# Convolution stage of a five-layer image kernel: quarter-unit pieces in an order computed at build time, norms per half image in one step, one depthwise half on TensorE

**Trace summary.** The page is one execution under the profiler, slowest core; times in us unless marked ns, Lnnn a source line. Parts: engine busy times, 40 slices in busy tenths (PEclk is TensorE's granted clock), DMA queues, the critical chain, the costliest instruction groups (busy, mean ns, idle before and its releaser), DMA issues. The chain is left out here.

```text
span 3203.1 us, 61193 instructions
## 1 busy us (share of the span) xinstructions
PE 2654.8 (83%) x23386; PEld 1418.1 (44%) x23386; DVE 2263.0 (71%) x2827; ACT 1710.0 (53%) x2771; POOL 366.6 (11%) x454
## 2 busy tenths in 40 slices
PE   6877677763999999999999968865778799988978
PEld 2323222221455455555555535332333364467565
DVE  7856556557788888888888852228778852677686
ACT  2010101001999999999999910415545433387563
POOL 0000000000000000000000000117767751000000
PEclk9888888885999999999999988886999999977957
DMA  4212202102310101101011020469989851000002
GB/s 151 71 62 75 97 34 72 66 13 72 104 27 19 37 7 39 40 6 39 4 39 39 7 78 0 140 183 353 336 298 331 310 200 70 4 2 2 2 2 106
DMA packets 105149, 283.17 MB, mean 88 GB/s; under 512 B 12556, under 2 KB 52876, under 8 KB 100980
## 3 DMA queue, kind: packets, MB, share of 16 engines
q0 software_dynamic: 42112, 152.08, 13.3%
q1 hardware_dynamic: 43036, 106.45, 11.1%
q10 hardware_dynamic: 19744, 20.98, 1.9%
HBM read 232.11 MB, written 47.34 MB: 87 GB/s over the span
## 5 line engine op out<-in xcount | busy, mean ns | idle before, releaser
L890 ACT ACTIVATE att_exp<-att_scores,att_affine_now 128x1368 f32<-128x1368 f32 x771 | 1034.5, 1402 | 10.0 <-PE att_scores L821 8.8
L821 PE MATMUL att_scores<-att_q_stack,att_k_stack 128*32 128x456 f16 x9276 | 814.0, 358 | 25.9 <-DMA att_k_stack<-unit_parts 17.3
L855 PE MATMUL att_pv<-att_exp,att_v_stack 128*32 128x456 f32 x4608 | 720.9, 547 | 0.0
L952 DVE TENSOR_TENSOR att_exp_sum<-att_exp_sum,att_exp 128x1368 f32<-128x1368 f32 x384 | 607.9, 1583 | 19.2 <-ACT att_exp L890 1.2
L345 PE MATMUL conv_pm<-conv_points,conv_w_points 128*128 128x504 f32 (+2 forms) x928 | 432.6, 630 | 163.1 <-DVE conv_frame L506 75.5
L835 PE MATMUL att_pv<-att_exp_sum,att_pick 128*32 128x456 f32 x1158 | 538.8, 547 | 0.0
L821 PEld LDWEIGHTS att_scores<-att_q_stack,att_k_stack 128*32 128x32 f16 x9276 | 333.0, 96 | 425.5 <-ACT att_exp L890 205.4
L1708 DVE SCALAR_TENSOR_TENSOR dcn_val<-dcn_gathered,corners_weight,dcn_val 128x256 f32<-128x256 f32 x864 | 354.9, 478 | 98.1 <-ACT dcn_val L1655 93.6
L948 DVE TENSOR_TENSOR att_exp_sum<-att_exp 128x1368 f32<-128x1368 f32 x192 | 303.8, 1582 | 110.4 <-ACT att_exp L890 110.4
L345 PEld LDWEIGHTS conv_pm<-conv_points,conv_w_points 128*128 128x128 f32 x928 | 188.2, 205 | 408.4 <-issue 230.7
L1631 POOL DMA_INDIRECT dcn_gathered<-corner_table,dcn_cur_idx x288 | 297.2, 1032 | 81.1 <-issue 67.8
(11 more groups left out here) (252 smaller groups left out, 2927.1 us busy)
## 6 DMA issues: line engine op xcount, KB each, us to landing
corner_table<-off_x_turned SPq DMA_DIRECT2D x64, 256.0 KB, 3.8
conv_w_even<-in_w_v SPq DMA_DIRECT2D x12, 960.0 KB, 4.9
att_q_stack<-unit_parts SPq DMA_DIRECT2D x36, 256.0 KB, 6.0
att_k_stack<-unit_parts SPq DMA_DIRECT2D x36, 256.0 KB, 6.9
unit_parts<-conv_halves ACTq DMA_DIRECT2D x32, 256.0 KB, 2.1
conv_w_odd<-in_w_v SPq DMA_DIRECT2D x12, 640.0 KB, 6.1
conv_w_even<-in_w_k SPq DMA_DIRECT2D x12, 384.0 KB, 3.2
att_v_stack<-v_turned SPq DMA_DIRECT2D x9, 512.0 KB, 10.1
```

Of the source, the lines that this page charges most:

```text
L821: mm = pe.matmul(sc[k:k + HD, mt % 2, c, 0:QC], ks[:, s, mt * P + k:mt * P + k + HD], qs[:, s, BEGIN[nb] + c * QC:BEGIN[nb] + (c + 1) * QC ...
L855: mm = pe.matmul(pv[c * HD:(c + 1) * HD, slot, 0:QC], vs[s][:, mt, :], e[:, mt % R, c, :], start=mt == 0, stop=mt == MT - 1)
L890: act.activation(e[:, mt % R, :, :], sc[:, mt % 2, :, 0:QC], ACT.Exp, scale=rate, bias=cur[:, slot, 1:2]).then_inc(exped, 1)
L952: dve.tensor_tensor(t, t, e[:, at + k, :, :], ALU.add).then_inc(added, 1)
```

**Starting point.**

| what | value |
|---|---|
| profiled execution, its own time | 3204.91 us |
| its span | 3203.1 us |
| median of the timed runs | 3198.84 us |
| PE busy over the span | 2654.8 us (83%) |
| DVE busy over the span | 2263.0 us (71%) |
| convolution stage, from the start to the last transpose store | 0 to about 792 us |
| first attention matmul | 805.06 us |
| load of one block of raw 5x5 weights: even rows, 960 KB, issue to landing | 4.9 us |
| the same: odd rows, 640 KB | 6.1 us |

**Reference program.**

```python
xc = jnp.transpose(x, (0, 3, 1, 2))
qkv = jnp.concatenate([_conv(xc, W1, 0), _conv(xc, W3, 1), _conv(xc, W5, 2)], axis=1)
qkv = _conv(qkv, Wdw, 1, groups=3 * c)
q, k, v = jnp.split(qkv, 3, axis=1)
...
def l2n(t):
    n = jnp.sqrt(jnp.sum(t * t, axis=-1, keepdims=True))
    return t / jnp.maximum(n, 1e-12)
q, k = (l2n(q), l2n(k))
attn = jnp.einsum('bhnc,bhmc->bhnm', q, k) * temperature
...
```

**Patch.** The order is now made by a list scheduler at build time (`conv_schedule`): it holds queues of steps for TensorE and VectorE, with written-in durations and delays, and always takes the step that can start first; ties go by the order in which the step kinds are listed. TensorE's half unit is cut into four pieces. The planes are steps of the same list. Squares, sums, inverse, spread, product and the two f16 parts now work on a whole half image (2048 pixels) at once, with one store per half; the product is written in place. The q results go out through four buffers, not two. The last depthwise half (block 1 of v, lower half; `ON_TENSOR`) is nine matmuls per chunk with diagonal weights. The three small PSUM tiles become one of four banks.

```diff
-def blocks_of_work():
...
-    taps = [2, 1, 2, 1, 2, 1] + [3] * 6 + [4] * 16
...
+HALVES = (((0, 0), 0), ((1, 0), 0), ((1, 0), 1), ((0, 0), 1), ((1, 1), 0), ((1, 1), 1), ((0, 1), 0), ((0, 1), 1),
+          ((2, 0), 0), ((2, 0), 1), ((2, 1), 0), ((2, 1), 1))
+TURNS = tuple(n for n, (blk, h) in enumerate(HALVES) if blk[0] == 2)
+ON_TENSOR = len(HALVES) - 1
+PIECES = 4
+SPENT = {"piece": (2.7, 4.4), "sums": 1.2, "spread": 1.2, "turn": 4.0, "diagonal": 7.8, "planes": 7.4,
+         "weights": (1.8, 4.0), "out": (1.4, 4.2), "invert": 3.8, "unit": 2.5, "low": 2.3, "diagonals": 2.3, "tap": 2.3}
+LATE = {"out": 0.9, "sums": 2.2, "invert": 0.8, "low": 2.2, "turn": 0.8, "image": 12.0, "pe": 22.0}
+def conv_schedule():
...
+        if step == "piece":
+            u = at[0] // 2
+            keys = [("planes", units[u][1], b) for b in range(CB)] + [("weights", u, ib) for ib in range(CB)]
+            return after(*keys, *([("out", at[0] - 2)] if at[0] >= 2 else []))
...
+        if step == "weights":
+            return after(*([("piece", 2 * at[0] - 3, PIECES - 1)] if at[0] >= 2 else []))
...
+    queues = {"pe": {"sums": ..., "spread": ..., "turn": ..., "piece": ..., "diagonal": ...},
+              "dve": {"out": ..., "weights": ..., "planes": ..., "low": ..., "unit": ..., "invert": ...,
+                      "diagonals": ..., "tap": ...}}
+    while any(q for steps in queues.values() for q in steps.values()):
+        start, _, engine, step = min((max(clock[engine], ready(step, *q[0])), place, engine, step)
+                                     for engine, steps in queues.items()
+                                     for place, (step, q) in enumerate(steps.items()) if q)
+        at = queues[engine][step].pop(0)
+        clock[engine] = ended[(step, *at)] = start + spent(step, *at)
+        order.append((step, *at))
...
-        pn = n.ps("pn", [P, CH])
-        pb = n.ps("pb", [P, 2, CH])
-        pt = n.ps("pt", [P, TC, P])
+        pb = n.ps("pb", [P, TC, CH])
...
+                def sums(j):
+                    pe.wait_ge(squared, j + 1)
+                    if j:
+                        pe.wait_ge(united, j)
+                    for c in range(TC):
+                        mm = pe.matmul(pb[c * HD:(c + 1) * HD, 0, :], heads[:, :], sq[:, c * CH:(c + 1) * CH],
+                                       start=True, stop=True)
+                    mm.then_inc(summed, 1)
+
+                def spread_norms(j):
+                    pe.wait_ge(inverted, 2 * (j + 1))
+                    for c in range(TC):
+                        rows = slice(c * HD, (c + 1) * HD)
+                        mm = pe.matmul(pb[:, c, :], pick[rows, :], nrm[rows, :], start=True, stop=True)
+                    mm.then_inc(spread, 1)
+
+                def diagonal(c):
...
+                    for k, t in enumerate((4, 0, 1, 2, 3, 5, 6, 7, 8)):
...
+                        mm = pe.matmul(padded(pm[:, c // 2, c % 2, :], SIDE)[:, y0 - row:y1 - row, x0:x1], diag[:, t, :],
+                                       padded(image(HALVES[ON_TENSOR][0]), SIDE)[:, y0 + dy:y1 + dy, x0 + dx:x1 + dx],
+                                       start=k == 0, stop=k == 8)
...
-                conv_unit(0, 0)
-                conv_unit(0, 1)
-                for kind, blk, a, b, i in order:
...
+                for step, *at in order:
+                    if step == "piece":
+                        piece(*at)
...
+                def high(j, at):
+                    act.wait_ge(united, j + 1)
+                    if j:
+                        act.wait_ge(half_stored, 16 * j)
+                    act.activation(half[:, 0, :], work[:, at % 2, :], ACT.Identity).then_inc(highed, 1)
...
+                def unit_half(j, at):
...
+                    dve.scalar_tensor_tensor(out=work[:, at % 2, :], in0=work[:, at % 2, :], scalar=UNIT_SCALE,
+                                             in1=pb[:, :, :].rearrange("p c n -> p (c n)"), op0=ALU.mult,
+                                             op1=ALU.mult).then_inc(united, 1)
...
+                def diagonals():
+                    dve.wait_ge(m_done, 2 * NU - 2)
+                    for t in range(9):
+                        ins = dve.tensor_scalar(diag[:, t, :], ident[:, :], wdws[:, HALVES[ON_TENSOR][0][0] * CB + CB - 1, t:t + 1],
+                                                None, ALU.mult)
+                    ins.then_inc(diagonals_made, 1)
```

More of the change, by code:

```diff
@@ L152, in points_of @@
     return (2 * pair, 2 * pair + 1)
-def blocks_of_work():
-    q, k, v = ([(i, ob) for ob in range(CB)] for i in range(3))
-    order = []
[L158 to L174, removed]
-    taps = [2, 1, 2, 1, 2, 1] + [3] * 6 + [4] * 16
[L176 to L185, removed]
@@ new lines, with after, outs_of, ready @@
+LATE = {"out": 0.9, "sums": 2.2, "invert": 0.8, "low": 2.2, "turn": 0.8, "image": 12.0, "pe": 22.0}
+def conv_schedule():
+    k, v = ([(i, ob) for ob in range(CB)] for i in (1, 2))
+    units = [(blk, pair) for blk in k for pair in PAIRS[:3]] + [(blk, pair) for blk in v for pair in PAIRS]
+    normed = [n for n in range(len(HALVES)) if n not in TURNS]
+    ended = {}
+    for u, (blk, pair) in enumerate(units):
+        for ib in range(CB):
+            if u == 0 or not pair:
+                ended["weights", u, ib] = 0.0
+    clock = {"pe": LATE["pe"], "dve": 0.0}
+    order = []
+    def after(*keys):
+        return max([0.0] + [ended.get(key, float("inf")) for key in keys])
+    def outs_of(blk):
+        return [("out", 2 * u + h) for u, (b, pair) in enumerate(units) if b == blk for h in range(2)]
+    def ready(step, *at):
+        if step == "piece":
+            u = at[0] // 2
+            keys = [("planes", units[u][1], b) for b in range(CB)] + [("weights", u, ib) for ib in range(CB)]
+            return after(*keys, *([("out", at[0] - 2)] if at[0] >= 2 else []))
+        if step in ("sums", "turn"):
+            return after(("diagonal", TC - 1) if at[0] == ON_TENSOR else ("tap", at[0], 8)) + LATE[step]
+        if step == "spread":
+            return after(("invert", *at))
+        if step == "diagonal":
+            return after(("diagonals", 0), *outs_of(HALVES[ON_TENSOR][0]))
+        if step == "out":
+            (kind, ob), pair = units[at[0] // 2]
+            image = [("tap", HALVES.index(((1, ob), 1)), 8)] if kind == 2 and pair == PAIRS[0] else []
+            return max(after(("piece", at[0], PIECES - 1)) + LATE[step], after(*image))
+        if step == "weights":
+            return after(*([("piece", 2 * at[0] - 3, PIECES - 1)] if at[0] >= 2 else []))
+        if step == "invert":
+            return after(("sums", *at)) + LATE[step]
+        if step == "unit":
+            return after(("spread", *at))
+        if step == "low":
+            return after(("unit", *at)) + LATE[step]
+        if step == "diagonals":
+            return after(("piece", 2 * len(units) - 3, PIECES - 1))
+        if step == "tap" and at[1] == 0:
+            (kind, ob), h = HALVES[at[0]]
+            buffer = after(*([("turn" if at[0] - 2 in TURNS else "low", at[0] - 2)] if at[0] >= 2 else []))
+            if kind:
+                return max(buffer, after(*outs_of((kind, ob))))
+            image = [("tap", HALVES.index(((0, 0), 1)), 8)] if ob else [("planes", 0, b) for b in range(CB)]
+            return max(buffer, after(*image) + LATE["image"])
+        return 0.0
+    def spent(step, *at):
+        cost = SPENT[step]
+        if step == "piece":
+            return cost[units[at[0] // 2][0][0] - 1]
+        if step == "weights":
+            return cost[units[at[0]][0][0] - 1]
+        if step == "out":
+            return cost[units[at[0] // 2][1] in (2, 3)]
+        return cost
+    queues = {"pe": {"sums": [(n,) for n in normed], "spread": [(n,) for n in normed], "turn": [(n,) for n in TURNS],
+                     "piece": [(i, p) for i in range(2 * len(units)) for p in range(PIECES)],
+                     "diagonal": [(c,) for c in range(TC)]},
+              "dve": {"out": [(i,) for i in range(2 * len(units))],
+                      "weights": [(u, ib) for u, (blk, pair) in enumerate(units) if pair and u for ib in range(CB)],
+                      "planes": [(pair, b) for pair in PAIRS for b in range(CB)], "low": [(n,) for n in normed],
+                      "unit": [(n,) for n in normed], "invert": [(n,) for n in normed], "diagonals": [(0,)],
+                      "tap": [(n, t) for n in range(len(HALVES)) if n != ON_TENSOR for t in range(9)]}}
+    while any(q for steps in queues.values() for q in steps.values()):
[5 more added lines that the diff above has]
+        order.append((step, *at))
+    return units, normed, order
@@ L202, in conv_qkv @@
         plus = n.sb("plus", [P, CH])
-        unit = n.sb("unit", [P, 2, CH])
-        sq = n.sb("squares", [P, CH])
+        sq = n.sb("squares", [P, HALF])
         nrm = n.sb("norms", [P, CH])
-        half = n.sb("halves", [P, 2, 2, CH], F16)
```

(256 more changed lines are left out.)

130 lines of the change are left out of this document (39 added, 91 removed).

**Effect.** Change in run time: -5.9%.

The changed kernel took 3009.47 us (median of 4 runs, 3004.74 to 3019.04) against 3199.77 us for the kernel before (4 runs, 3197.29 to 3206.88): a ratio of 0.9406, 95% interval 0.9378 to 0.9433. The profiled execution took 3010.65 us, its span is 3008.9 us. The forecast was 3036 us, 2995 to 3090.

What follows compares the result with a forecast made beforehand. No engine is full in the convolution stage's main stretch; TensorE and VectorE wait in turns. Saving about 145 us there (670 to 525) and 18 at the end, together about 163 us, gives 3036 us, range 2995 to 3090.

Steps and rivals of the forecast that it cites:

- the main stretch: Convolution stage from 62 us to the last `out` at about 732 us: about 525 us forecast instead of 670.
- reading of the bound: Main stretch of the convolution stage: no engine full, TensorE busy 492 and VectorE 421 of 670 us, waiting in turns.
- The way to the other side: Convolution stage: fixed order misjudges weight loads and slow clock, queues stall as before; near 3215 us, chance of slower 0.02.
- mechanism: Main stretch: pieces a quarter as long, with `out` placed as soon as it can run, remove most of the alternation.
- The term for the weights: VectorE in the main stretch: 30 to 60 us added, as second weight steps wait for loads of 5 to 6 us.
- imperfect interlock and a clock that still dips: Main stretch: the allowance with which the forecast took about 525 us instead of 670.
- The six us taken off for longer norm instructions: VectorE's 421 us in the main stretch: some 6 us less for fewer, longer norm instructions.
- The end, behind the last `out`: After 732 us: last half, 1.28 + 18.66 us, moves from VectorE to TensorE; 60 us become about 42.
- Nothing after the stage changes: Kernel after the convolution stage: no change in time claimed.

**Why the prediction was right, and what it mis-sized.**

The main cause of the gain is the order. Before, TensorE and VectorE idled in turns in the convolution stage, each behind work that its queue held first: VectorE stood 93.4 us before the products of the norms, for a spread on TensorE, and stands 1.0 us now. With the old fixed order put back and everything else of the change kept, the kernel took 3163.68 us against 3009.47 us, and the stage was 156.9 us longer, of 201.7 us that the whole change took from it. Part of this may come by way of TensorE's clock, which the order changes too: the same 928 convolution records were busy 428.6 us in the old order (granted clock 0.85 in the main stretch) and 403.5 us in the new (0.93). No run separates the two.

The forecast's reading of the bound was right: neither engine was full, the two waited for each other, and a better order would remove most of that. VectorE's idle time in the main stretch, from 62 us to the last `out` (the step in which VectorE adds the convolution's products into an image), fell from 249 to 63 us at nearly the same busy time (421 and 424 us). The way to the other side that the forecast named, near 3215 us, was given without a sum and did not come: misjudged loads cost 49.1 us and not the whole gain, and the diagonals ran at a granted clock of 1.00.

Its mechanism was half right. It named two means, pieces of a quarter of a half unit and placing each `out` as soon as it can run. Only the placing counts: with the scheduler kept and whole half units on TensorE, the kernel took 3008.12 us, and its stage ended within 1.0 us of the changed kernel's. A spread that stands behind 20 us of convolution cost nothing there, because VectorE's list has other steps at that place.

The term for the weights was right in cause and size. The forecast added 30 to 60 us on VectorE because the scheduler sets the second weight step of a unit before its load can have landed; the trace shows 49.1 us of such waits, 41.2 us of them in the main stretch. They lay on the path: with the load's delay written into the scheduler's table 3.6 us of the waits were left, the stage was 49.7 us shorter and the kernel took 2954.68 us.

The step that failed in size is the main stretch, taken as 525 us for "imperfect interlock and a clock that still dips"; it is 487 us. The floor by the forecast's own terms was 445 to 475 us: VectorE's 421 us less 6 for the norms plus 30 to 60 for the weights. Some 50 to 80 us were added on top. Measured, all VectorE idle time other than the two weight waits in that stretch (34.1 + 7.1 us) is 63 - 41 = 22 us. The clock did dip, to 0.55 in a 49 us lull, but TensorE was waiting for VectorE there, which was busy in 42 of the 49 us. The six us taken off for longer norm instructions came: the products and their f16 parts took VectorE 22.0 + 22.1 = 44.1 us before and 18.3 + 18.3 = 36.6 us now. The busy time of the stretch did not fall by them because other work moved into it: 4.2 us from the first 62 us, 4.8 us from the end, and 1.9 us for making the diagonals.

The end, behind the last `out`, taken as 42 us instead of 60, is 38.5 us, and that it came so near is partly luck. The forecast had TensorE do the last half beside the half before it, and left out that there the diagonals are slower than VectorE's steps of the depthwise convolution (taps): 30.6 us for 20 us. With the last half back on VectorE the stage was 9.7 us longer, not the 18 us of the forecast: the diagonals and the transposes keep TensorE busy for 35.7 us, so the end changed its engine rather than lose the half. The traces show the rest. With the last half on VectorE the end is 46.6 us: three taps of an earlier half, 7 us, now run before the last `out`, and from the first of the last transposes to the last store's issue it is 5.4 us instead of 11.2 us.

"Nothing after the stage changes" held for the work but not for one execution. The profiled one is 7.5 us longer after the stage, while its indirect gathers, first to last, took 482.9 us instead of 471.6 us. Over the six profiled kernels, all alike from there on, that stretch took 466.1 to 485.3 us; what is left after the first attention matmul without it differs by 5.5 us.

In the old order the remaining parts of the change brought 44.8 us, all of it ahead of the diagonals: the last `out` began 51.7 us earlier than in the kernel before, and the end behind it, where they run, was 7.0 us longer. Up to that `out` VectorE was 4.8 us less busy and 46.9 us less idle. The traces suggest why, without a run that isolates it: the norm matmuls (sums and spread) hold TensorE for 33.5 + 30.9 = 64.4 us in the kernel before and for 8.5 + 9.1 = 17.6 us in the one with the old order and the merged steps, and where the engines take turns, these 46.8 us of TensorE's time would show in the total.

**What to carry to other kernels.**

Where two in-order engines exchange work and both show idle time, look first at what stands in front of the awaited step in the other's queue; placing steps by readiness moved 157 us here, and cutting them finer moved nothing. A build-time scheduler is only as good as its table: a load that depends on a step, missing from it, cost 49 us on the engine that had become the bound. When work goes from the bounding engine to an idle one at the end of a stage, add up the idle one's own chain before counting the gain.

**What the runs showed of the hardware.**

Eight matmul records that spread a norm took 3.88 us with 128-row operands before, and 1.14 us with 32-row operands in four different row groups, at a full clock both times: 3.4 times as fast for the same 512 columns each. The Trainium skill, "TensorE: Matmul & The Clock Gate", section "Measured speedup vs the span model", gives 3.07 times for four row tiles of 32 rows and 512 columns, without naming a data type; the trace, with f32, agrees in kind and is somewhat above.

In a lull of the convolution stage, 226 to 275 us of the changed kernel, TensorE was busy for 4.2 us, at a granted clock of 0.55. The first 10 convolution records after it took 6.27 us, at a granted clock of 0.71 from 275.0 to 281.2 us; 20 records from 282.2 us on took 8.69 us at 1.00: 0.63 against 0.43 us each. The granted clock was 0.50, the lower of its two levels (1.2 and 2.4 GHz), from 275 to 278 us, and 1.00 from 279 us on.

The indirect gathers took between 466.1 and 485.3 us in six profiled kernels that do the same there; in these executions most of the scatter behind the convolution stage lies in this stretch.
